# A two-layer cross-attention kernel: the turns over the batch written out in sequence, with constant waits, in place of hardware loops

## The chip, the cores and the metric

One core of one Trainium2 chip runs the whole program. Its engines are TensorE (PE, with its weight loads shown apart as PEld), VectorE (DVE), ScalarE (ACT), GpSimd (POOL) and SyncE (SP, which only issues transfers here). Each has an instruction stream of its own, and they meet through semaphores. The metric is the time of one execution on the device, in microseconds (us); of several executions the median is taken.

## The reference

`x` is 8 batches of 512 tokens by 512 features, the context `ctx` 8 times 120 by 512. Two layers follow each other, each a gated cross-attention and a gated feed-forward part:

```python
x = x + jnp.tanh(g_xattn[0]) * _L0_xattn_ref(_layernorm(x), ctx, ctx, ...)   # 16 heads, top-12 of 120 keys, softmax
x = x + jnp.tanh(g_ffn[0])   * _L0_ffn_ref(_layernorm(x), w1, b1, w2, b2)    # expert b for batch b, 512 -> 2048 -> 512, gelu
x = x + jnp.tanh(g_xattn[1]) * _L1_xattn_ref(_layernorm(x), ctx, itok, ...)  # low-rank q and kv, rotary, window of 3 keys
x = x + jnp.tanh(g_ffn[1])   * _L1_ffn_ref(_layernorm(x), ...)               # ternary weights, low-rank side path, relu squared
```

All of it is in float32; the kernel splits every float32 operand of a matmul into a high and a low float16 part and takes three products (`product`, L478 and L1369).

## The kernel before, in words

`layer0` (L98) and `layer1` (L841) run one after the other, with a barrier between them and the tensor `mid` in HBM as what the first hands to the second. Each layer gives every engine a function `turn`, which holds one batch's attention (batch `b`) woven together with the feed-forward part of the batch before (`c`). Layer 0 also weaves in the context of the batch after (`nxt`). With eight batches this makes nine turns: the first has no `c`, the last has no `b`. Each turn reads and writes the same tiles in SBUF and banks in PSUM. Only the batch number differs, which stands in two places: in the addresses of the transfers between HBM and SBUF, and in the values that the semaphore waits compare with. `Signal.at` (L72) computes such a value as `b * per + (n + 1)`, and `wait` (L93) hands it to the engine.

The order of the turns is set by a function `turns` in each layer (L223, L1172), which every engine calls with its own `turn`; SP in layer 1 has its loop at L1193. In layer 0 turn 0, turn 7 and turn 8 are written out in sequence, and turns 1 to 6 are the body of a hardware loop `eng.Fori(0, B - 2)`. In layer 1 turn 0 and turn 8 are written out, and turns 1 to 7 are the body of `eng.Fori(0, B - 1)`. Inside such a loop `c` is not a number but a register, so `s.at(b, n)` becomes arithmetic on a register of the engine, done ahead of the wait. At the end of the body each engine counts, compares and jumps back. The trace shows these as instructions of lines L226, L1175 and L1193 (the loops) and L95 (the waits). A jump is taken five times in layer 0 and six times in layer 1, on each engine; after the last pass the engine falls through into the next turn.

Layer 0 at the border of two turns: PE ends turn `b` with the last transpose of the normalised residual (L500) and the last product of the feed-forward part of `c` (L619). DVE adds that to the residual `xb` (L794), ACT stores `xb` to `mid` (L468) and comes to its jump. The next turn begins with the first hidden tile on PE (L480, which waits for DVE's `res2`), while ACT and DVE split the next weight tiles into their parts `w1x0`, `w1x1`, `w1x2` (ACT L367, DVE L702). The first transposes of the next batch (L500 on `xn`) follow after the third hidden tile.

Layer 1 at the border: PE ends with the last transpose of the residual (L1391), ACT copies it (L1262), DVE forms its low part (L1640). The next turn begins on PE with the transposes of the next context `cx` (L1401), which wait for its load by SP (L1184) and for an earlier low part. Then come the low-rank products into `bU` (L1371), which wait for DVE's last low part, then the first hidden tile with its low-rank end (L1452). Later in the turn four projections of the queries follow the feed-forward part, with ACT, DVE and POOL between them, and then sixteen steps of attention: transposes of `qk` (L1514), scores (L1371 to L1373 into `bS`), softmax on DVE, POOL and ACT, transposes of the weights `ex` (L1560), and the products with the values (L1573).

Of the kernel before, what the change touches and what calls it, by code (L numbers as in the profile page):

```python
# [15 lines left out]
B = 8  # L16
# [76 lines left out]
def wait(eng, s, b, n):  # L93

    eng.wait_ge(s.sem, s.at(b, n))  # L95


def layer0(nc, io):  # L98
# [6 lines left out]
    with ExitStack() as ctx:  # L105
# [117 lines left out]
        def turns(eng, turn):  # L223

            turn(0, None, 1)
            with eng.Fori(0, B - 2) as c:  # L226
                turn(c + 1, c, c + 2)
            turn(B - 1, B - 2, None)
            turn(None, B - 1, None)

        @block.sync
        def _(sp):
# [5 lines left out]
            def turn(b, c, nxt):  # L238
# [37 lines left out]
                if b is not None:  # L276

                    load_w1(b, 0)
                    load_w1(b, 1)

            turns(sp, turn)

        @block.gpsimd
        def _(pool):
# [23 lines left out]
            def turn(b, c, nxt):  # L308
# [16 lines left out]
                if b is not None:  # L325
                    for k in range(STATIONS):
# [5 lines left out]
                        if (r - RES_AT) % 4 == 0 and 0 <= (r - RES_AT) // 4 < NT:  # L332
                            power(NT + (r - RES_AT) // 4)

            turns(pool, turn)

        @block.scalar
        def _(act):
# [11 lines left out]
            def turn(b, c, nxt):  # L350
# [115 lines left out]
                if c is not None:  # L466
                    wait(act, res2, c, NT)
                    act.dma_start(mid_v[c], xb[:]).then_inc(x_out.sem, 16)  # L468

            turns(act, turn)  # L470
            act.wait_ge(x_out.sem, B * 16 + 1)

# [368 lines left out]
def layer1(nc, io):  # L841
# [8 lines left out]
    with ExitStack() as ctx:  # L850
# [78 lines left out]
        with ExitStack() as sctx:  # L929
# [39 lines left out]
            @block.sync  # L969
            def _(sp):  # L970
                for n in range(NS + NTERN):
                    if n >= NB:

                        last = n - NB
                        if last < NS:
                            sp.wait_ge(s_lo, last + 1)
                        else:
                            sp.wait_ge(s_round, last + 1 - NS)
                    if n < NS:
                        src, rows, cols, _ = SPLIT[n]  # L980
                        if n < 2:
                            dst = stage[n][:, 0:cols].rearrange("p (k n) -> p k n", k=NK)
                            src = src.rearrange("(k p) n -> p k n", p=P)
                        else:
                            dst = stage[n % NB][0:rows, 0:cols]
                        sp.dma_start(dst, src).then_inc(s_ld[n % NB], 16)
                    else:
                        c = n - NS
                        if c < 4:
                            src = io["L1_ffn_w_fc"][c * 4 * P:(c + 1) * 4 * P, :].rearrange("(m p) n -> p m n", p=P)  # L990
                            sp.dma_start(stage[n % NB].rearrange("p (m n) -> p m n", m=4), src).then_inc(s_ld[n % NB], 16)
                        else:
                            c -= 4
                            sp.dma_start(stage[n % NB], io["L1_ffn_w_proj"][c * P:(c + 1) * P, :]).then_inc(s_ld[n % NB], 16)
# [22 lines left out]
            def _(act):  # L1017
# [3 lines left out]
                for n, (_, rows, cols, dst) in enumerate(SPLIT):  # L1021
                    act.wait_ge(s_ld[n % NB], 16 * (n // NB + 1))
                    nc.scalar.activation(dst[0], stage[n % NB][0:rows, 0:cols], ACT.Copy, scale=WS).then_inc(s_hi, 1)
# [36 lines left out]
            def _(dve):  # L1060
# [7 lines left out]
                for n, (_, rows, cols, dst) in enumerate(SPLIT):  # L1068
                    dve.wait_ge(s_hi, n + 1)
                    vec.scalar_tensor_tensor(dst[1], stage[n % NB][0:rows, 0:cols], WS, dst[0], ALU.mult, ALU.subtract)\  # L1070
                        .then_inc(s_lo, 1)
# [100 lines left out]
        def turns(eng, turn):  # L1172

            turn(0, None)
            with eng.Fori(0, B - 1) as c:  # L1175
                turn(c + 1, c)
            turn(None, B - 1)

# [2 lines left out]
        @block.sync  # L1181
        def _(sp):
            def load(b):
                sp.dma_start(cx[0:KEYS, :], io["ctx_1024"][b]).then_inc(ld_c, 16)  # L1184
                sp.dma_start(xin[:], x_v[b]).then_inc(ld_x, 16)
                sp.dma_start(segi[:], io["seg"][b]).then_inc(ld_s, 16)

            def store(b):
                wait(sp, res2, b, NT)
                sp.dma_start(out_v[b], xo[:]).then_inc(x_out.sem, 16)  # L1190

            load(0)
            with sp.Fori(0, B - 1) as b:  # L1193
                wait(sp, res1, b, NT)
                load(b + 1)
                store(b)
            store(B - 1)
            sp.wait_ge(x_out.sem, B * 16 + 1)

        @block.gpsimd  # L1200
        def _(pool):
            prime(pool, [rstd_done, spread, shifted, roped, res2, x_out])
            def turn(b, c):
# [29 lines left out]
                if b is not None:  # L1233
                    rotate(0)
                    rotate(1)
                    for s in range(S2):
# [10 lines left out]
                        if s - 1 in Y_SLOT:  # L1247
                            power(NT + Y_SLOT.index(s - 1))

            turns(pool, turn)  # L1250

        @block.scalar
        def _(act):
# [3 lines left out]
            def turn(b, c):  # L1257
# [73 lines left out]
                if b is not None:  # L1331
# [4 lines left out]
                    for s in range(S2):  # L1336
# [21 lines left out]
                        if s - 4 in Y_SLOT:  # L1358
                            x_high(NT + Y_SLOT.index(s - 4))

            turns(act, turn)

        @block.tensor
        def _(pe):
# [10 lines left out]
            def turn(b, c):  # L1375
# [155 lines left out]
                if b is not None:  # L1531
# [4 lines left out]
                    for s in range(S2):  # L1536
# [61 lines left out]
                        if s - 3 in Y_SLOT:  # L1598
                            x_transpose(NT + Y_SLOT.index(s - 3))

            turns(pe, turn)

        @block.vector
# [263 lines left out]
```

## Time and profile before

| | |
|---|---|
| three runs, median | 3133.64 us (3131.85, 3133.64, 3140.19) |
| the profiled execution, its own time | 3128.73 us |
| span of that execution, first to last instruction | 3126.9 us, 47807 instructions |
| mean granted TensorE clock over the span | 0.929 of full speed |
| PE / PEld / DVE / ACT / POOL busy, share of the span | 85% / 47% / 59% / 44% / 28% |
| layer 0, setup between, layer 1 | about 0 to 1402 us, 1402 to 1517 us, 1517 to 3127 us |

The span is what the profiler saw between the first and the last instruction; 1.8 us of the profiled execution's time lie around it. Busy shares count work on the engines; arithmetic on registers, waits and jumps belong to the engine's own issuing part (PEldq, ACTq and so on in the rows below) and are not counted as busy. PE's issuing part runs ahead of the array by a number of queued instructions, so a PE record of a jump can lie beside matmuls that are still being worked off.

### The profile page before, as it was taken

The numbers are of one execution on the slowest core, as the hardware profiler recorded it, in microseconds if no ns is written. First come the engines' busy times: TensorE is split into PE (matmuls) and PEld (weight loads), VectorE is DVE, ScalarE is ACT, GpSimd is POOL, SyncE is SP. The second block draws the span as 40 slices with busy tenths as digits, with TensorE's granted clock in tenths as the row PEclk, the third lists the DMA queues.
The fourth block names the chain that finished last, engine by engine and source line by source line (L and its number), as shares of the span: only waits on it lengthen the run. The fifth ranks groups of instructions, "written<-read, shape, count | busy, mean of one in ns | idle before, by whom it ended". The sixth has DMA issues, their size and how long they took to land.

```text
span 3126.9 us, 47807 instructions
## 1 busy us (share of the span) xinstructions
PE 2645.9 (85%) x15456; PEld 1482.0 (47%) x15456; DVE 1857.2 (59%) x4726; ACT 1372.0 (44%) x3155; POOL 891.7 (29%) x1108
## 2 busy tenths in 40 slices
PE   3799998999999999991598879888798888987888
PEld 1545454555545454540364544634446345454453
DVE  4667685858676767534374654745547455474462
ACT  2556564746464647435443323423234232332332
POOL 1707071625343443400130311303113021130220
PEclk8699999999999999995699999999999998998999
DMA  2030303122221313135000000000000000000000
GB/s 81 1 124 16 128 26 102 52 94 59 84 70 65 88 54 96 46 97 188 17 1 17 14 18 14 1 18 14 18 6 9 18 14 18 1 15 18 14 1 14
DMA packets 67008, 135.42 MB, mean 43 GB/s; under 512 B 8137, under 2 KB 9161, under 8 KB 64688
## 3 DMA queue, kind: packets, MB, share of 16 engines
q1 hardware_dynamic: 62032, 123.23, 12.3%
q10 hardware_dynamic: 4224, 8.39, 0.7%
q8 instruction: 150, 2.46, 0.3%
q0 software_dynamic: 480, 0.34, 0.1%
q14 instruction: 122, 1.00, 0.1%
HBM read 106.77 MB, written 16.78 MB: 40 GB/s over the span
## 4 chain that ended last, share of the span: by engine, by line
PE 24%; issue 17%; POOL 5%; DVE 4%; ACT 2%; POOLq 0%; DMA 0%; DVEq 0%
PE l_bS L1466 2%; PE l_bW L1467 2%; PE l_bW L1466 2%; PE l_bS L1467 1%; POOL l_qk L1215 1%; POOL l_qk L1216 1%; PE l_bT L1391 1%; PE l_bW L1371 1%; POOL l_ex L1242 1%; PE l_bW L1372 1%; PE l_bW L1373 1%; DVE l_stat L1623 1%; PE l_bO L1573 1%; PE l_bU L1482 1%; PE l_bT L1371 1%
## 5 line engine op out<-in xcount | busy, mean ns | idle before, releaser
L319 POOL TENSOR_SCALAR ex<-sc,top 128x120 f32<-128x120 f32 x512 | 357.4, 714 | 366.4 <-DVE top L764 326.3
L413 ACT ACTIVATE ex<-ex,nb 128x120 f32<-128x120 f32 x512 | 195.7, 383 | 76.1 <-POOL ex L323 73.9
L1242 POOL TENSOR_TENSOR l_ex<-l_sc,l_smax 128x480 f32<-128x480 f32 x128 | 126.3, 986 | 332.2 <-DVE l_smax L1784 331.2
L480 PE MATMUL bM<-w2xh,hxh 128*128 128x512 f16 x512 | 200.9, 392 | 0.0
L481 PE MATMUL bM<-w2xl,hxh 128*128 128x512 f16 x512 | 200.7, 392 | 0.0
L482 PE MATMUL bM<-w2xh,hxl 128*128 128x512 f16 x512 | 199.9, 390 | 0.0
L1319 ACT ACTIVATE l_qkth<-l_bT 128x512 f16<-128x512 f32 x128 | 76.4, 597 | 273.5 <-PE l_bT L1514 273.5
L1206 POOL TENSOR_TENSOR l_rstd<-l_vare,l_half 128x1 f32<-128x1 f32 x64 | 41.4, 647 | 492.2 <-DVE l_vare L1627 492.2
L323 POOL TENSOR_TENSOR ex<-ex,sc 128x480 f32<-128x480 f32 x128 | 155.8, 1217 | 10.7
L311 POOL TENSOR_TENSOR rstd<-vare,half 128x1 f32<-128x1 f32 x64 | 42.1, 658 | 368.2 <-DVE vare L679 368.2
L559 PE MATMUL bP<-ident,ex 128*120 128x128 f32 x512 | 85.1, 293 | 59.3 <-ACT ex L413 29.7
L401 ACT ACTIVATE sc<-bS 128x480 f32<-128x480 f32 x128 | 72.7, 568 | 134.0 <-PE bS L482 133.7
L761 DVE MATCH_REPLACE8 rep<-top,sc 128x120 f32<-128x120 f32 x512 | 131.3, 268 | 0.1
L1724 DVE TENSOR_TENSOR l_qktl<-l_bT,l_qkth 128x512 f16<-128x512 f32 x128 | 87.9, 687 | 68.0 <-ACT l_qkth L1319 67.9
L1371 PE MATMUL l_bW<-l_owh,l_aoth 128*128 128x512 f16 x256 | 101.6, 397 | 31.1 <-DVE l_xr L1803 31.1
L1514 PE MATMUL l_bT<-l_ident,l_qk 128*128 128x128 f32 x512 | 83.4, 287 | 48.8 <-POOL l_qk L1216 33.8
L789 DVE TENSOR_TENSOR hxl<-hp,hxh 128x512 f16<-128x512 f32 x128 | 93.8, 733 | 48.1 <-ACT hxh L377 48.1
L1717 DVE TENSOR_TENSOR l_rm<-l_bU,l_trig 128x512 f32<-128x512 f32 x128 | 82.2, 683 | 67.0 <-PE l_bU L1504 65.8
L1707 DVE CAST l_hx1h<-l_rl 128x512 f16<-128x512 f32 x64 | 27.3, 427 | 158.8 <-ACT l_rl L1304 158.8
L1226 POOL COPY l_kch<-l_kch 64x1800 f16<-64x1800 f16 x8 | 13.4, 1681 | 362.2 <-DVE l_kcl L1688 362.2
L1707 DVE CAST l_hx0h<-l_rl 128x512 f16<-128x512 f32 x64 | 34.1, 534 | 138.8 <-ACT l_rl L1304 138.8
L764 DVE MAX8 top<-rep 128x8 f32<-128x120 f32 x512 | 108.2, 273 | 13.8
(416 smaller groups left out, 8002.6 us busy)
## 6 DMA issues: line engine op xcount, KB each, us to landing
w1r<-w SPq DMA_DIRECT2D x128, 256.0 KB, 2.7
w2r<-w SPq DMA_DIRECT2D x128, 256.0 KB, 2.7
xin<-x SPq DMA_DIRECT2D x8, 1024.0 KB, 5.7
xb<-xr SPq DMA_DIRECT2D x8, 1024.0 KB, 4.8
mid<-xb ACTq DMA_DIRECT2D x8, 1024.0 KB, 4.8
l_xin<-mid SPq DMA_DIRECT2D x8, 1024.0 KB, 5.8
out<-l_xo SPq DMA_DIRECT2D x8, 1024.0 KB, 4.3
l_xo<-L_ffn_w_fc SPq DMA_DIRECT2D x2, 1024.0 KB, 6.3
```

The lines of the kernel that those rows point to most:

```text
L319: ins = nc.gpsimd.tensor_scalar(ex[i % 2][:, j, :], sc[i % NSC][:, j, :], top2[i % NSC][:, j, TOP - 9:TOP - 8], LOWEST, ALU.is_lt, ALU.mult)
L323: nc.gpsimd.tensor_tensor(ex[i % 2][:], ex[i % 2][:], sc[i % NSC][:], ALU.add).then_inc(cut_done.sem, 1)
L413: ins = nc.scalar.activation(ex[i % 2][:, j, :], ex[i % 2][:, j, :], ACT.Exp, bias=nb[:, i % 2, j:j + 1], scale=EXP0, accum_out=rsum[:, i ...
L480: mm(out, lhs(0), rhs(0), start=(k == 0), stop=False)
L481: mm(out, lhs(0), rhs(1), start=False, stop=False)
L482: return mm(out, lhs(1), rhs(0), start=False, stop=(k == n - 1))
L761: ins = vec.match_replace(rep[:, j, :], top1[s % NSC][:, j, :], sc[s % NSC][:, j, :], LOWEST)
L764: ins = vec.max(top2[s % NSC][:, j, :], rep[:, j, :])
L1242: nc.gpsimd.tensor_tensor(ex[s % 3][:], sc[s % 2][:], smax[:, s % 2, :].unsqueeze(2).to_broadcast([P, HG, KEYS]), ALU.subtract)\
L1371: mm(out, lhs(0), rhs(0), start=(k == 0), stop=False)
L1466: mm(bM[m % 2][:], w, xtb[0][:, k, :], start=(k == 0), stop=False)
L1467: mm(bM[m % 2][:], w, xtb[1][:, k, :], start=False, stop=False)
```

## The change

In each layer the loop over the inner turns becomes a Python loop, which writes the same turns out one behind the other. `c` is then a number, so that waits compare with constants and transfers have constant addresses. Nothing within a turn changes: the same tiles, the same order of the work, the same semaphores and the same values to wait for. Every engine gets the nine turns of both layers in sequence, with no register arithmetic for waits and no jump.

```diff
@@ -223,7 +223,7 @@
         def turns(eng, turn):
 
             turn(0, None, 1)
-            with eng.Fori(0, B - 2) as c:
+            for c in range(B - 2):
                 turn(c + 1, c, c + 2)
             turn(B - 1, B - 2, None)
             turn(None, B - 1, None)
@@ -1172,7 +1172,7 @@
         def turns(eng, turn):
 
             turn(0, None)
-            with eng.Fori(0, B - 1) as c:
+            for c in range(B - 1):
                 turn(c + 1, c)
             turn(None, B - 1)
 
@@ -1190,7 +1190,7 @@
                 sp.dma_start(out_v[b], xo[:]).then_inc(x_out.sem, 16)
 
             load(0)
-            with sp.Fori(0, B - 1) as b:
+            for b in range(B - 1):
                 wait(sp, res1, b, NT)
                 load(b + 1)
                 store(b)
```

## Rows read from the trace of the kernel before

**Rows 1.** Instructions of the loops' lines: PE's jump, min/median/max ns

```profile
L226 PEldq COMPARE_BRANCH  x6: 83/3332/3732, 331.4 to 1156.5; - x6
...
L1175 PEldq COMPARE_BRANCH  x7: 82/5397/5556, 1852.0 to 3046.3; - x7
```

**Rows 2.** Waits, longest first: us in total, times, longest us

```profile
ACT w1x1h L367 <- issue: 31.8, 5, 6.5
...
PEld l_bT L1401 <- issue: 30.8, 6, 5.5
```

**Rows 3.** Timeline of PE, layer 1, from turn 0 into turn 1

```profile
1657.42 0.66 PE L1391 MATMUL l_bT<-l_ident,l_xn 128*128 128x128 f32 x4 [2.82 <-DVE l_xn L1633]
1658.23 1.06 PE L1401 MATMUL l_bT<-l_ident,l_cx 120*128 120x120 f32 x4 [0.16 <-DMA l_cx<-ctx]
1659.49 0.59 PE L1371 MATMUL l_bU<-l_xtbh,l_vwh 128*16 128x512 f16 x1 [0.20 <-DVE l_xtbl L1640]
...
1668.00 0.39 PE L1452 MATMUL l_bS<-l_lrz,l_lru 96*128 96x512 f16 x1 [1.25 <-DVE l_lrz L1701]
```

**Rows 4.** The same at the first and the last jump of layer 1

```profile
1851.93 0.66 PE L1391 MATMUL l_bT<-l_ident,l_xn 128*128 128x128 f32 x4 [2.82 <-DVE l_xn L1633]
1857.72 1.06 PE L1401 MATMUL l_bT<-l_ident,l_cx 120*128 120x120 f32 x4 [5.13 <-issue]
...
1868.29 0.39 PE L1452 MATMUL l_bS<-l_lrz,l_lru 96*128 96x512 f16 x1 [1.26 <-DVE l_lrz L1701]
...
2846.17 1.11 PE L1391 MATMUL l_bT<-l_ident,l_xn 128*128 128x128 f32 x4 [2.82 <-DVE l_xn L1633]
...
2861.98 0.39 PE L1452 MATMUL l_bS<-l_lrz,l_lru 96*128 96x512 f16 x1 [1.26 <-DVE l_lrz L1701]
```

**Rows 5.** Windows of these borders: us, busy PE PEld DVE ACT POOL, clock, DMA

```profile
1657.00:1668.00 11.00, 8.97 (x42) 3.73 (x43) 3.70 (x7) 2.61 (x5) 0.00 (x0) 0.84 0.31 106
...
2846.00:2862.00 16.00, 10.04 (x43) 4.21 (x44) 3.47 (x7) 2.61 (x5) 0.00 (x0) 0.68 0.21 70
```

**Rows 6.** The loop's line in layer 0 at the last jump, ACT

```profile
L226 ACTq COMPARE_BRANCH  x1: 45/45/45, 999.6 to 999.6; - x1
...
L226 ACTq FUSED_REGOPS  x1: 50/50/50, 1003.8 to 1003.8; - x1
```

**Rows 7.** Timeline of PE, layer 0: first jump, last jump, fall-through into turn 7

```profile
334.12 0.38 PE L619 MATMUL bM<-b2w,upper 128*128 128x512 f16 x1
...
350.35 0.49 PE L500 MATMUL bT<-ident,xn 128*128 128x128 f32 x3
...
996.17 0.38 PE L619 MATMUL bM<-b2w,upper 128*128 128x512 f16 x1
...
1010.51 0.49 PE L500 MATMUL bT<-ident,xn 128*128 128x128 f32 x3
...
1159.18 0.38 PE L619 MATMUL bM<-b2w,upper 128*128 128x512 f16 x1
...
1171.61 0.60 PE L500 MATMUL bT<-ident,xn 128*128 128x128 f32 x4
```

**Rows 8.** Timeline of PE, layer 0: third output product of turns 6 and 7

```profile
1136.75 0.38 PE L588 MATMUL bY<-bow,upper 128*128 128x512 f16 x1
...
1297.66 0.38 PE L588 MATMUL bY<-bow,upper 128*128 128x512 f16 x1
```

**Rows 9.** Windows of layer 1's attention in turns 0 and 2

```profile
1559.90:1634.00 74.10, 66.57 (x562) 47.80 (x562) 58.21 (x97) 32.94 (x60) 25.94 (x31) 1.00 0.00 1
1950.30:2025.50 75.20, 66.49 (x562) 47.69 (x562) 58.05 (x97) 31.67 (x59) 25.93 (x31) 1.00 0.01 5
```

**Rows 10.** Instructions of the waits' line (L95): PE's register arithmetic

```profile
L95 PEldq ALU_OP  x617: 32/32/39, 172.0 to 3013.5; - x155
```

**Rows 11.** Windows of layer 1's projections in turns 3 and 2

```profile
2129.40:2148.40 19.00, 15.12 (x50) 4.70 (x48) 8.02 (x19) 3.10 (x5) 6.34 (x6) 0.76 0.15 56
1934.40:1950.40 16.00, 12.12 (x52) 4.39 (x49) 8.02 (x19) 3.10 (x5) 6.31 (x6) 1.00 0.13 51
```

**Rows 12.** The loop's line in layer 1 at the last jump, POOL

```profile
L1175 POOLq COMPARE_BRANCH  x1: 45/45/45, 2845.0 to 2845.0; - x1
L1175 POOLq FUSED_REGOPS  x1: 59/59/59, 2845.2 to 2845.2; - x1
```

## The prediction

> **What bounds the kernel now.** I first read the profile's page: PE is the busiest engine, yet a sixth of the chain that ended last is "issue", time for which no wait on other work is found. The change touches only what the engines' issuing parts do, so I next asked what the loops' own lines cost. PE's jump back takes a median of 3332 ns in layer 0 and 5397 ns in layer 1, while the pass that falls through takes 82 or 83 ns [rows 1]. A jump is therefore not dear as an instruction; what is dear is to go on at the target. Then the view of waits says where that time meets the work: ACT stands idle before its weight split w1x1 five times, and PE before the context's transposes six times, both with nothing but issue to wait for [rows 2]. Five and six are the numbers of jumps taken. The other idle times named "issue" are short and many and belong to no jump.
>
> The timeline then gives the price of a border between two turns. Layer 1 has one border where the program simply runs on, from turn 0 into the loop's first pass, and six with a jump. Where it runs on, PE comes from the last transpose (L1391) to the low-rank product that closes the first hidden tile (L1452) in 1668.00 - 1657.42 = 10.58 us [rows 3]. At the first jump that is 1868.29 - 1851.93 = 16.36, at the last 2861.98 - 2846.17 = 15.81; the six lie between 15.73 and 16.63 with a mean of 16.09 [rows 4]. The idle time of some 5 us also brings the clock down: the mean granted clock is 0.68 in the window at the jump, against 0.84 where it runs on, the levels being 1.2 and 2.4 GHz [rows 5].
>
> In layer 0 the same measure, from the last feed-forward product (L619) to the next batch's first transpose (L500), is 350.35 - 334.12 = 16.23 us at the first jump, 1010.51 - 996.17 = 14.34 at the last, and 1171.61 - 1159.18 = 12.43 where the loop falls through into turn 7 [rows 7]. PE's own jump costs little there: the first one lasts from 331.4 for 3.7 us [rows 1], and the matmul at 334.12 [rows 7] is worked off from the queue meanwhile. It is ACT that is late: it jumps at 999.6 and has its next instruction at 1003.8 [rows 6], and behind that stands w1x1, then DVE's low part of it, then PE's second hidden tile.
>
> **The change, part by part.**
> *Layer 1's jumps go.* Six borders become like the one that runs on: 6 x (16.09 - 10.58) = 33.1 us. PE is the engine that sets the end there, and the hidden tiles after L1452 depend on it, so all of it counts. With the first and last jump as ends, it is 31 to 35. What is late next is seen at the border that runs on: PE waits 0.16 us for the load of cx and 0.20 for DVE's last low part [rows 3].
>
> *Layer 0's jumps go.* The five borders hold 16.23, 17.23, 14.38, 14.34 and 14.34 us, of which [rows 7] show the first and the last; over 12.43 each that is 14.4 us in all. The last three give 1.9 each, and if the surplus of the first two had another cause, the sum would be 5 x 1.9 = 9.6. I take 14.4, because in those two the second low stretch of the clock directly follows the gap that ACT's jump leaves.
>
> *Register arithmetic before waits goes.* PE has 617 such operations of 32 ns [rows 10], the others similar ones. Turn 0 of layer 1 is already without them. From the first transpose of qk to the last of ex it takes 74.1 us for 562 matmuls, turn 2 takes 75.2 for the same 562, both at full clock [rows 9]. That is 1.1 us in each of 7 turns, 7.7 us. It could also come from turn 0 having no feed-forward part before it, so the low end is 0. Outside the attention PE's queue is mostly full and I count nothing; scaled by length, the 66 us of hidden tiles would give at most 1 us in each turn, 7 in all. In layer 0, turn 7 is written out and turn 6 is not: 1297.66 - 1171.61 = 126.05 against 1136.75 - 1010.51 = 126.24 us [rows 7, 8]. That is 0.2 in each of 6 turns, 1.2 us.
>
> *Constant addresses for transfers, no counters.* SP runs ahead of the work or waits for it, and saves a few register operations before each transfer. Beside the waits that cover them I count 0.
>
> *Straight code is added* on every engine. Turn 7's pace, just shown, says that it costs nothing; the rival below prices the contrary.
>
> *The clock's low stretches move.* In layer 1's projections some turns fall to a mean granted clock of 0.76 and take 19.0 us, others stay at 1.00 and take 16.0 [rows 11]. Five of the seven loop turns are of the slow kind. The gaps that precede this stay in the code, but turns that begin earlier meet them otherwise. All five gone would give 15 us, two more would cost 6; I take 0 and keep both ends.
>
> The jump's price is also where the Trainium skill speaks against this change. The rows give 5397 ns for a taken jump and 82 for one not taken. "Advanced Engine Details and Errata", section Control Flow Timing, puts a compare-and-branch at about 108 ns. By that figure, an estimate, eleven jumps would be worth about 1.2 us and the sum would shrink to the register arithmetic; the trace's own records disagree with it for a taken jump.
>
> Sum: 33.1 + 14.4 + 7.7 + 1.2 = 56.4 us. The profiled execution took 3128.7, so its like would take 3072.3. The median of the runs shown is 4.9 above it, which I carry over: 3077 us. With all low ends the gain is 31 + 9.6 + 0 + 0 - 6 = 35; with all high ends 35 + 14.4 + 7.7 + 1.2 + 7 + 15 = 80.
>
> **The rivals.**
> *Only layer 1's jumps pay.* In layer 0 the first hidden tile waits for DVE's xb whether or not there is a jump, and the register arithmetic may be covered by other waits, as it nearly is in layer 0 now. Then 33 us go and the time is 3101. Against it stands that the fall-through border is 1.9 us shorter than the three best with a jump. Chance 0.10.
>
> *The jump is not what is paid for.* The long records might be time in which the engine would have waited anyway, so that the border stays as it is and only register arithmetic of 8.9 us goes: 3125, which is within 0.3%. That is also how it would come out by the figure of the Trainium skill's "Advanced Engine Details and Errata", section Control Flow Timing, just named. Against it: nothing else releases PE or ACT at these places [rows 2], and the border without a jump is 5.5 us shorter. Chance 0.05.
>
> *Slower: code that stays within reach now has to be brought in.* POOL's first instruction after its jump comes 0.2 us later [rows 12], so its body, unlike ACT's in layer 0, is still at hand; written out, it is new code in every turn. If each of the 16 turns in which POOL serves an attention then held one wait like ACT's, 1003.8 - 999.6 = 4.2 us [rows 6], and it lay on POOL's part of the softmax chain, that would cost 67 us, and the time would be 3133.6 - 56.4 + 67 = 3144. It decides from 14 such waits on the path (56.4 / 4.2). Against it: turns 7 of layer 0 and 0 of layer 1 are straight on POOL too, and are as fast or faster [rows 7, 8, 9]. Chance 0.03.
>
> **How the numbers follow.** The forecast has 0.82, the rivals 0.10, 0.05 and 0.03. The predicted time is the forecast's, 3077. The range takes the high ends of the terms, 3133.6 - 80 = 3054, and on the other side the low ends (3099) and the first rival (3101): 3054 to 3102. A measurement of this kernel can tell about 0.3%, 9 us, from no change. The forecast and the first rival are faster by more: 0.92. The second rival is the same, 0.05; the third is slower, 0.03.
>
> **What would show it.** Right: lines L226, L1175 and L1193 have no instruction left, and L95 no arithmetic. PE waits before L1401 for the load of cx and for under half a microsecond; L1391 to L1452 takes about 10.6 us at all seven borders, with a mean clock over 0.8. ACT's wait before w1x1 is no longer "issue", and L619 to L500 takes about 12.4 us. Layer 1's attention takes 74.1 us where the clock is full. Wrong on the jumps: the borders keep 16 and 14 us under another wait's name. Wrong on straight code: idle times of 3 us and more by "issue" on POOL, ACT or SP in the middle of a turn. Wrong on the clock alone: borders as forecast, but the share of turns with slow projections far from five in seven.

## The result, and the profile after the change

| | before | after |
|---|---|---|
| median, same chip | 3132.74 us (3130.07 to 3140.19) | 3091.18 us (3079.21, 3081.5, 3100.86, 3113.39) |
| ratio | | 0.9861, 95% interval 0.983 to 0.9892 |
| profiled execution, its own time | 3128.73 us | 3079.21 us |
| end of layer 0 (last L619) in that execution | 1401.9 us | 1374.6 us |

The change is faster by 41.6 us; 56.4 were forecast. The time lies in the range of 3054 to 3102. One thing has no counterpart before: the four executions of the changed kernel lie 34 us apart, those of the old one 10.

The page of the profile after, its busy shares, granted clock, chain and instruction queues:

```profile
span 3077.4 us, 44423 instructions
PE 2646.5 (86%) x15456; PEld 1490.7 (48%) x15456; DVE 1850.0 (60%) x4726; ACT 1371.7 (45%) x3155; POOL 892.9 (29%) x1108
PEclk8699999999999999995699999999999998999999
q8 instruction: 125, 2.05, 0.3%
q14 instruction: 97, 0.79, 0.1%
PE 38%; DVE 6%; issue 3%; ACT 2%; POOL 1%; DMA 0%; POOLq 0%; DVEq 0%
```

The program executes 3384 instructions fewer, and its queues of kind "instruction" move 125 and 97 packets, against 150 and 122 before. The sixth of the chain that was "issue" is down to 3%, and PE stands in its place. The waits of line 95 by engine, against the 617 operations on PE's registers in [rows 10]:

```profile
L95 ACTq EVENT_SEMAPHORE  x1111: 17/17/38, 79.5 to 3060.8; - x186
L95 PEldq EVENT_SEMAPHORE  x1029: 51/51/5549, 30.5 to 2989.7; - x172
L95 DVEq EVENT_SEMAPHORE  x457: 21/21/50, 32.3 to 3061.9; - x153
L95 POOLq EVENT_SEMAPHORE  x160: 17/43/43, 1529.5 to 2961.0; - x160
```

No register operation is left, and lines 226 and 1175, the jumps of [rows 1, 6, 12], have no instruction at all. What ACT's weight split waits for now, in the groups by line (after the second bar: idle time before the group, and what ended it):

```profile
L367 ACT ACTIVATE w1x1h<-w1r 128x512 f16<-128x512 f32 x40 | 25.1, 628 | 12.8 <-DVE xb L794 12.8
```

and in the view of waits the largest that are still for "issue" on PE and on POOL:

```profile
PE l_bT L1514 <- issue: 30.3, 40, 1.2
...
POOL ex L319 <- issue: 21.8, 37, 1.1
```

Of the 31.8 us of "issue" before w1x1 [rows 2] nothing is left: those splits wait for DVE's `xb`, real work. L1401 has gone from the waits for "issue" but for 0.4 us. On POOL, ACT and SP no such wait in the middle of a turn is longer than the 1.1 us of the row for `ex`, and that one stood before the change as well, if smaller:

```profile
POOL ex L319 <- issue: 5.2, 13, 1.0
```

POOL's idle time before `ex` has not grown with it (354.8 us in all, against 366.4). Now the borders. Timeline of PE after: first and last inner border of layer 0, then two borders of layer 1.

```profile
329.92 0.38 PE L619 MATMUL bM<-b2w,upper 128*128 128x512 f16 x1
...
342.35 0.60 PE L500 MATMUL bT<-ident,xn 128*128 128x128 f32 x4
...
972.12 0.38 PE L619 MATMUL bM<-b2w,upper 128*128 128x512 f16 x1
...
984.55 0.60 PE L500 MATMUL bT<-ident,xn 128*128 128x128 f32 x4
...
1821.28 0.72 PE L1391 MATMUL l_bT<-l_ident,l_xn 128*128 128x128 f32 x4 [2.82 <-DVE l_xn L1633]
1821.96 1.04 PE L1401 MATMUL l_bT<-l_ident,l_cx 120*128 120x120 f32 x4
...
1831.79 0.47 PE L1452 MATMUL l_bS<-l_lrz,l_lru 96*128 96x512 f16 x1 [1.26 <-DVE l_lrz L1701]
...
2600.20 1.11 PE L1391 MATMUL l_bT<-l_ident,l_xn 128*128 128x128 f32 x4 [2.82 <-DVE l_xn L1633]
2601.10 1.01 PE L1401 MATMUL l_bT<-l_ident,l_cx 120*128 120x120 f32 x4
...
2612.26 0.39 PE L1452 MATMUL l_bS<-l_lrz,l_lru 96*128 96x512 f16 x1 [1.25 <-DVE l_lrz L1701]
```

In layer 0 the borders take 12.43 us, all six of them, where [rows 7] had 16.23 and 14.34. In layer 1 the 5.13 us before L1401 [rows 4] are gone everywhere. The border takes 10.51 in one turn and 12.06 in another, though both run the same instructions. The windows of these two turns show where they part. Columns as in [rows 5]; for each turn the border, the projections, the attention and the rest up to the next border. The last row is one inner turn of layer 0.

```profile
1821.30:1831.80 10.50, 8.83 (x43) 3.73 (x43) 3.26 (x6) 2.61 (x5) 0.00 (x0) 0.84 0.25 92
...
1897.90:1916.00 18.10, 14.13 (x50) 4.61 (x48) 8.03 (x19) 3.10 (x5) 6.29 (x6) 0.85 0.15 58
1916.00:1990.50 74.50, 66.76 (x562) 48.00 (x562) 58.13 (x97) 31.66 (x59) 25.92 (x31) 0.99 0.01 1
1990.50:2012.30 21.80, 15.33 (x90) 8.96 (x88) 11.78 (x25) 3.47 (x6) 1.65 (x3) 1.00 0.06 16
...
2600.20:2612.30 12.10, 10.23 (x43) 4.45 (x44) 3.32 (x6) 2.61 (x5) 0.00 (x0) 0.73 0.22 81
...
2678.00:2695.00 17.00, 13.04 (x51) 4.48 (x49) 8.02 (x19) 3.10 (x5) 6.30 (x6) 0.92 0.16 62
2695.00:2773.20 78.20, 70.59 (x561) 50.26 (x561) 58.10 (x97) 31.66 (x59) 25.92 (x31) 0.93 0.01 1
2773.20:2798.20 25.00, 18.54 (x90) 9.73 (x88) 11.83 (x25) 3.47 (x6) 1.64 (x3) 0.86 0.05 13
...
663.40:811.50 148.10, 140.52 (x802) 79.50 (x801) 106.96 (x362) 89.00 (x255) 67.86 (x86) 0.99 0.21 61
```

The counts and the work of DVE, ACT and POOL are the same; only the clock differs. The first turn takes 191.0 us in all, the second 198.0, and the whole difference lies in stretches where the granted clock is at 1.2 GHz: some of the attention, its end and the border. In the profiled execution two of the seven turns with a feed-forward part and an attention take 191.0, two about 195, three 198.0. A turn with a 5 us jump in it took 195 to 202 before. So layer 1 lost its jumps, and its seven turns gain only 22.9 us, where the terms for them had 40.8; the experiments ask why.

### The profile page after: what moved, and what is told of

Its sections match the earlier page's. It is cut to its first block, busy times and chain, and to the rows that moved or that the text cites. A ratio compares the mean times of both kernels' runs of the same rounds, so it can differ in the third digit from the quotient of the medians.

```text
span 3077.4 us, 44423 instructions
## 1 busy us (share of the span) xinstructions
PE 2646.5 (86%) x15456; PEld 1490.7 (48%) x15456; DVE 1850.0 (60%) x4726; ACT 1371.7 (45%) x3155; POOL 892.9 (29%) x1108
## 4 chain that ended last, share of the span: by engine, by line
PE 38%; DVE 6%; issue 3%; ACT 2%; POOL 1%; DMA 0%; POOLq 0%; DVEq 0%
PE l_bT L1514 2%; PE l_bW L1371 2%; PE l_bW L1466 2%; PE l_bW L1467 2%; PE l_bW L1373 2%; PE l_bW L1372 2%; PE l_bS L1466 2%; PE l_bU L1371 2%; PE l_bS L1467 2%; PE l_bO L1573 2%; PE l_bP L1560 1%; PE l_bU L1504 1%; PE l_bU L1372 1%; PE l_bU L1373 1%; PE l_bT L1391 1%
## 5 line engine op out<-in xcount | busy, mean ns | idle before, releaser
L319 POOL TENSOR_SCALAR ex<-sc,top 128x120 f32<-128x120 f32 x512 | 358.3, 716 | 354.8 <-DVE top L764 324.6
L1707 DVE CAST l_hx1h<-l_rl 128x512 f16<-128x512 f32 x64 | 27.3, 426 | 159.5 <-ACT l_rl L1304 159.4
```

The lines of the kernel that those rows point to most:

```text
L319: ins = nc.gpsimd.tensor_scalar(ex[i % 2][:, j, :], sc[i % NSC][:, j, :], top2[i % NSC][:, j, TOP - 9:TOP - 8], LOWEST, ALU.is_lt, ALU.mult)
```

## The experiments

Two theories went in. **Theory J**: what is paid for is the engines' restart after a jump, PE's in layer 1 and ACT's in layer 0. **Rival R**: what is paid for is the register arithmetic ahead of the waits, and the jump falls in time that would be idle anyway. From the third pair on the question was also the **clock**: whether layer 1 gives time back by falling to 1.2 GHz.

**Each layer alone.** Before, with one layer's loops written out (for the second, SP's loop also):

```diff
-            with eng.Fori(0, B - 2) as c:
+            for c in range(B - 2):
```


> Layer 0 written out, layer 1 with its loops. Theory J (the price is the stall behind a taken jump, on the one engine whose next work the border waits for): the borders of layer 0 (L619 to L500) take 12.4 us each, as in the changed kernel, those of layer 1 keep 15.7 to 16.6; 14 us go by the borders and up to 27 with the low stretches of the clock that the changed kernel no longer has in layer 0, so 3106 to 3119. Rival C (the gain is mostly a matter of where the clock's low stretches fall over the whole program): the time is anywhere between 3090 and 3135 and layer 1's turns differ from those of the kernel before by more than 3 us each.


```diff
-            with eng.Fori(0, B - 1) as c:
+            for c in range(B - 1):
```


> Layer 1 written out, layer 0 with its loop. Theory J: layer 1's borders (L1391 to L1452) fall to 10.5 to 12.2 us, layer 0's stay at 14.3 to 17.2; 23 to 33 us go, 3100 to 3110. The two halves (this run and the one with layer 0 alone) add up to the whole change's 42 us within 10. Rival C: they do not add up, or the borders change in the layer that was left alone.

Layer 0 alone gives 3090.87 us, a ratio of 0.987 (0.9823 to 0.9918). Layer 1 alone gives 3121.79, 0.9958 (0.9933 to 0.9983). Both missed theory J's ranges, in opposite directions: the part worth 15.6 in the forecast gives 42, the part worth 41 gives 11. Their sum is 52.9 us, 11 more than the whole change, so the halves don't add up, which is what rival C expected. The borders did about what was forecast in both (12.43 in layer 0; 11.9 to 12.1 in layer 1 where the jumps were). What misses is elsewhere. From here on, time at 1.2 GHz in layer 1 is summed over its seven turns, from L1391 to L1391, and in layer 0 from batch 1's first transpose (L500) to the last L619. In the first kernel's profile layer 0 ends 28.6 us earlier than before, and layer 1, whose code is unchanged, gains another 17 in its turns, with 106 us at 1.2 GHz against 143. In the second's, layer 1's turns come down by only 15 us in all, four of the seven to 198.0 or above, with 161 us at 1.2 GHz.

**One engine in each layer, and all the others.** Only ACT is written out in layer 0 and only PE in layer 1; the second kernel is the converse.

```diff
-        def turns(eng, turn):
+        def turns(eng, turn, straight=False):
...
+            if straight:
+                for c in range(B - 2):
+                    turn(c + 1, c, c + 2)
+            else:
+                with eng.Fori(0, B - 2) as c:
+                    turn(c + 1, c, c + 2)
...
-            turns(act, turn)
+            turns(act, turn, True)
```


> One engine written out in each layer: ACT in layer 0, PE in layer 1; all others keep their loops and register waits. Theory J: the borders are as short as in the changed kernel, 12.4 us in layer 0 and 10.5 to 12.2 in layer 1, though DVE still stalls about 3 us behind its own jump; the time lies within 10 us of the changed kernel's, 3080 to 3101. Rival N (the next engine's stall takes over: DVE in both layers, PE in layer 0): layer 1's border keeps 13 us or more, layer 0's 14 or more, and less than half the gain is left, 3112 or more.

> The complement: everything written out but ACT in layer 0 and PE in layer 1, which keep their loops. Theory J: the borders stay as before, 14.3 us or more in layer 0 and 15.7 or more in layer 1, and at most 9 us go by the register arithmetic on the other engines: 3124 to 3135. Rival R (arithmetic on registers before the waits carries a good part): 15 us or more go with the borders unchanged, 3118 or less.

The two engines alone give 3083.85 us, 0.9849 (0.9808 to 0.989), as much as the whole change. All the others together give 3124.95, 0.9965 (0.9943 to 0.9987). With ACT alone straight, layer 0's borders are 12.36 us; with everything but ACT they stay at 14.3 to 17. With PE alone, layer 1's are 10.5 to 12.2; with everything but PE 15.8 to 16.1 after each jump. The same border of layer 0 in the two kernels (four lines further down in their source):

```profile
973.42 0.38 PE L623 MATMUL bM<-b2w,upper 128*128 128x512 f16 x1
...
985.78 0.60 PE L504 MATMUL bT<-ident,xn 128*128 128x128 f32 x4
...
993.66 0.38 PE L623 MATMUL bM<-b2w,upper 128*128 128x512 f16 x1
...
1010.71 0.60 PE L504 MATMUL bT<-ident,xn 128*128 128x128 f32 x4
```

So the engines that the prediction named are the ones. The pair doesn't tell jump from arithmetic, since both go on those engines, but it tells whose arithmetic counts. From batch 1's first transpose to the last L619 layer 0 takes 1219.4 us before and 1192.8 after the change, 1198.0 with ACT alone straight and 1219.6 with all but ACT straight: in layer 0 what the loop costs is ACT's, and the register operations that the other engines keep cost 5 us at most.

**Registers without a jump.** The changed kernel with `c` in a register again, set from a constant at each turn; so the arithmetic is back and no engine jumps (SP in layer 1 stays constant). Layer 1's edit, to which layer 0's corresponds:

```diff
-            for c in range(B - 1):
-                turn(c + 1, c)
+            with eng.register() as r:
+                for k in range(B - 1):
+                    eng.reg_mov(r, k)
+                    c = eng.snap(r, min_val=0, max_val=B - 2)
+                    turn(c + 1, c)
```


> The changed kernel's straight code without any jump, but every wait and address of the inner turns computed from a register again (SP's loop in layer 1 stays written out). Theory J: borders as in the changed kernel, 12.4 us in layer 0 and 10.5 to 12.2 in layer 1; layer 0's turns longer by 0 to 0.6 us, layer 1's attention at full clock by 0.5 to 1.1; the time lies within 10 us of the changed kernel's median of 3091. Rival R (the register arithmetic is a good part of the gain): 15 us or more of the gain are lost, 3106 or more.

3099.92 us, 0.9897 (0.9857 to 0.9937): 9 above the change, but neither kernel's clock is held, and the profile shows two things at once. Layer 1's borders are 10.5 to 10.6 us, so without a jump the border is short whatever the arithmetic: rival R is wrong there. Layer 0, though, ends at 1395.0, 20 us later than after the change, and layer 1's turns take 194 to 195. Of the 20, 8 are there already at batch 1's first transpose (189.9 us against 181.8), behind turn 0, whose waits use no register, and the next kernel is 7 late there with no register in layer 0 (188.7). That leaves 12 in layer 0, so the arithmetic isn't small either.

**A short jump.** The changed kernel with an empty loop of two passes on PE ahead of each inner turn of layer 1:

```diff
             for c in range(B - 1):
+                if eng is nc.tensor:
+                    with eng.Fori(0, 2):
+                        eng.nop(nofuse=True)
                 turn(c + 1, c)
```


> The changed kernel, with a loop of two passes over an empty instruction on PE at each of layer 1's seven borders: one taken jump each, whose target is a few instructions back. Theory J says that a taken jump costs little where its target is still at hand: under 0.5 us at a border, 10.5 to 12.7 us from L1391 to L1452, and PE's jump record under 200 ns. Rival B (each taken jump costs PE 5 us, wherever it goes): borders of 15.5 us or more, 33 us more in all than with the changed kernel.

Instructions of the empty loop's line, min/median/max ns:

```profile
L1177 PEldq COMPARE_BRANCH  x14: 76/142/363, 1641.1 to 2829.4; - x14
```

Seven of these 14 jump back and take 207 to 363 ns, the seven that fall through 76, against 5397 for the jump to the start of a turn [rows 1]. The border takes 12.05 to 12.08 us in all seven turns, where rival B had 15.5 or more (the lines stand three further down in this kernel):

```profile
2036.94 1.11 PE L1394 MATMUL l_bT<-l_ident,l_xn 128*128 128x128 f32 x4 [2.82 <-DVE l_xn L1636]
...
2048.99 0.39 PE L1455 MATMUL l_bS<-l_lrz,l_lru 96*128 96x512 f16 x1 [1.26 <-DVE l_lrz L1704]
```

The same instruction is cheap when its target is near. What costs is a far target. "Runtime: NRT & Kernel Launch" of the Trainium skill, section Instruction fetch mechanics, says that a taken branch to a target outside the instructions at hand has to fetch it before execution goes on; these two records agree.

The trace of before shows the fetch itself. Its DMA queues while PE's first jump of layer 1 lasts (1852.0 to 1857.4), then over as long a stretch at the border that runs on (1657.5 to 1662.9):

```profile
q1 hardware_dynamic: 653, 1.01, 56.1%
q8 instruction: 1, 0.02, 1.2%
q14 instruction: 1, 0.01, 0.4%
...
q1 hardware_dynamic: 642, 0.99, 52.3%
```

In that trace 27 taken jumps leave their engine without its next instruction for 2.8 to 5.6 us (PE and DVE in both layers, ACT in layer 0), and in each of these times an instruction queue starts a packet of 8 or 16 KB. The other 28 go on after 0.2 to 0.3 us (POOL, SP, and ACT in layer 1), and none has such a packet; nor has any of the empty loop's. All 55 go back to the start of their loop's body, and the bodies with a stall have 336 instructions or more on their engine, the others 219 or fewer.

The kernel with the empty loop takes 3100.47 us, 0.9871 (0.9837 to 0.9905). In the profiled execution, the slowest of its four (3091.11 to 3109.85), layer 0's turns are as after the change, and all seven turns of layer 1 take 198.0, none 191.0. A jump of a third of a microsecond can't cost 7 us; three turns of the changed kernel take the same 198.0 without one, so it is the clock's pattern.

**The clock held.** The changed kernel with 19 matmuls in each turn of layer 1 whose results nothing reads, between the projections and after the first transpose of the queries:

```diff
+                    def fill(bank, n):
+                        for _ in range(n):
+                            mm(bank[:], kuw[0][:, 0:P], kuw[0][:, 0:512], start=True, stop=True)
+
                     for n in range(4):
                         project(n)
+                        fill(bT[1], (5, 3, 5, 3, 5)[n])
                     q_transpose(0)
+                    fill(bT[1], (5, 3, 5, 3, 5)[4])
                     q_transpose(1)
```


> The changed kernel with 19 matmuls of 128x512 put into layer 1's projections in each of 8 turns, where PE waits for ACT and DVE (0.69 to 1.5 us each); their results go to a bank that is free there and are never read. Theory C (low stretches of the clock that follow PE's gaps take back layer 1's gain): the projections hold full clock, L1452's last to L1514's first takes 16 us or less and the attention 74 to 75.5 in all turns, against 17 and 78.2 in the changed kernel's slow turns; 3 to 4 us go in each slow turn, 10 to 25 in all, 3066 to 3081. Rival D (the low stretches are not tied to these gaps, or come at the next gap instead): no gain, and if the added work does not fit the gaps up to 19 x 0.215 = 4 us more in each turn, 3091 to 3124.

Then the same with 8 more ahead of the last output product and 10 ahead of the last transpose of the weights:

```diff
+                        if s == Y_SLOT[NT - 1]:
+                            fill(bP, 8)
...
+                        if s == S2 - 2:
+                            fill(bP, 10)
```


> As the run before, and in addition 8 such matmuls ahead of the last output product and 10 ahead of the last transpose of each turn of layer 1, where PE waits 2.16 and 2.82 us. Theory C: from the last transpose of ex to the last of the residual it takes 21.8 us in all turns, against 25.0 in the changed kernel's slow ones; all inner turns of layer 1 take 191 us or less, against up to 198, and 3040 to 3062 is reached, below both kernels, with less spread between runs than the changed kernel's 34 us. Rival D: the tail keeps 23 to 25 us in part of the turns, or the added work lengthens it by up to 18 x 0.215 = 3.9 us each.

The first takes 3052.15 us, 0.9727 (0.9701 to 0.9753), and its five executions lie within 0.8 us. The second takes 3036.45, 0.9683 (0.9656 to 0.971). The kernel before took 3136.9 beside them, on another chip than the changed kernel's. Adding work takes 39 and 55 us off the changed kernel's 3091.18. Both gain more than theory C had. Windows of one turn of the first (border, projections, attention, rest):

```profile
2014.10:2024.60 10.50, 8.64 (x42) 3.79 (x42) 3.27 (x6) 2.61 (x5) 0.00 (x0) 0.84 0.26 94
...
2090.70:2107.97 17.27, 15.43 (x67) 5.88 (x66) 8.58 (x20) 3.10 (x5) 6.35 (x6) 1.00 0.16 61
2107.97:2181.93 73.96, 67.28 (x566) 48.08 (x565) 57.56 (x97) 31.70 (x59) 25.95 (x31) 1.00 0.01 1
2181.93:2205.43 23.50, 17.03 (x89) 9.36 (x88) 11.79 (x25) 3.48 (x6) 1.65 (x3) 0.93 0.06 12
```

and of the second (border, attention, rest):

```profile
2009.46:2019.08 9.62, 7.55 (x43) 3.28 (x43) 3.20 (x6) 2.61 (x5) 0.00 (x0) 1.00 0.28 102
...
2102.05:2176.01 73.96, 67.29 (x567) 48.09 (x565) 57.56 (x97) 31.66 (x59) 25.94 (x31) 1.00 0.01 1
2176.01:2197.81 21.80, 19.23 (x107) 10.66 (x106) 11.79 (x25) 3.47 (x6) 1.65 (x3) 1.00 0.07 16
```

With the projections filled, the clock stays at 2.4 GHz through them and the attention behind them, and every turn takes 191, though the projections take 17.3 us and not the 16 or less that theory C had. With the end filled too, most turns take 188.3 and the border 9.61. The stretches at 1.2 GHz in layer 1 fall from 154 us after the change to 61 and 14. So the idle gaps between the projections, which the change leaves as they are, took the time back.

**The change with the projections filled on both sides.** The 19 matmuls were put into three more kernels: the one before, the one with only layer 0 written out, and the one with registers and no jump. A fourth kernel tried another spread of the fill: 5 ahead of the first projection, then 3, 6, 3, 6, none before the second transpose, with the end filled.

> The kernel before, with both loops, and the 19 added matmuls in layer 1's projections. With layer 1's clock held after the projections, theory J puts the whole change at 5 to 6 us for each of layer 1's six jumps, 0.5 to 1.1 for the register arithmetic of each of its seven inner turns and 14 to 27 in layer 0, 48 to 70 us: this kernel takes 3100 to 3122 where its straight twin took 3052.2. Rival S (layer 1's jumps are worth only the 11 us that the run with layer 1 alone showed, whatever the clock does): 3077 to 3092.

> Layer 0 written out, layer 1 with its loops, and the same added matmuls. Against the twin with both layers straight (3052.2) this is layer 1's part at a clock that is held; against the run with both loops it is layer 0's. Theory J: layer 1's part is 6 x 5 to 5.6 for the jumps and 4 to 8 for the arithmetic, so 3086 to 3094, and layer 0's 14 to 27. Rival S: layer 1's part stays near 11, 3059 to 3068.

> Straight code without jumps, register arithmetic before every wait of the inner turns, and the same added matmuls. Against the twin with constants (3052.2) this is the price of the register arithmetic alone. Theory J: 0.5 to 1.1 us in each inner turn of layer 1 and 0.2 to 1 in layer 0, 5 to 14 in all, 3057 to 3066. Rival R (the arithmetic is a good part of the gain; the earlier run without the added matmuls had layer 0 at 1395 us instead of 1375): 20 us or more, 3072 or more.

> Written out, with the added matmuls fitted to the gaps: 5 ahead of the first projection (into a bank free there), then 3, 6, 3 and 6 behind the four, none before the second transpose, and the 8 and 10 at the turn's end. Theory C: L1452's last to L1514's first falls from 17.3 to 16 us or less with the clock held, 1 us or more in each of 7 turns, 3024 to 3032. Rival D (the clock falls again where fewer matmuls stand at the end of the projections): attention over 75 us in part of the turns, 3036 or more.

| with the 19 matmuls | us | ratio to the kernel before |
|---|---|---|
| loops in both layers | 3127.8 | 0.997 (0.9953 to 0.9986) |
| only layer 0 written out | 3095.22 | 0.9872 (0.9845 to 0.9899) |
| registers, no jump | 3095.33 | 0.9868 (0.9846 to 0.989) |
| written out | 3052.15 | 0.9727 (0.9701 to 0.9753) |

The last row is from another chip; the kernel before took 3136.9 us there and 3138.39 beside the other three. The other spread of the fill gave 3038.82 us, 0.9687 (0.9668 to 0.9706), no better than 3036.45 and short of what it was expected to give: the projections still take 17.3 us.

The table's first three times lie above what Theory J had for them, and the first two above rival S too. With the projections filled the change is worth 3127.8 - 3052.15 = 75.7 us, not 41.6; the two chips differ by some 1.5 us. Layer 1's part is 3095.22 - 3052.15 = 43.1, layer 0's 3127.8 - 3095.22 = 32.6. The arithmetic alone is 3095.33 - 3052.15 = 43.2, far above what Theory J had for it and what rival R expected (20 us or more), and the jumps alone 3127.8 - 3095.33 = 32.5. Windows of one turn with only layer 0 written out (border, attention; layer 1 has its loops):

```profile
2022.91:2039.16 16.25, 10.13 (x42) 3.99 (x42) 3.28 (x6) 2.61 (x5) 0.00 (x0) 0.68 0.18 64
...
2122.15:2197.21 75.06, 67.45 (x567) 48.08 (x566) 57.56 (x97) 31.66 (x59) 25.94 (x31) 1.00 0.00 1
```

and with registers and no jump (border and attention in layer 1; then a long and a short turn of layer 0):

```profile
2040.14:2052.31 12.17, 10.29 (x43) 4.45 (x43) 3.29 (x6) 2.61 (x5) 0.00 (x0) 0.72 0.22 82
...
2135.51:2210.60 75.09, 67.45 (x566) 48.08 (x565) 57.57 (x97) 31.70 (x59) 25.98 (x31) 1.00 0.01 1
...
346.69:499.60 152.91, 145.29 (x802) 81.22 (x801) 108.33 (x364) 89.07 (x255) 68.09 (x86) 0.96 0.21 61
673.00:821.57 148.57, 140.96 (x802) 79.23 (x801) 108.13 (x364) 89.05 (x255) 68.23 (x86) 0.99 0.20 61
```

In that kernel PE again has 617 register operations in line 95, as in [rows 10]. The attention at full clock takes 75.06 with loops, 75.09 with registers alone and 73.96 with constants: 1.1 us a turn, and it is the arithmetic, not the jump. Nearly all of it is PE's own: among turns with 1.2 us at 1.2 GHz in their attention, it takes 74.46 after the change, 74.67 with PE alone straight and 75.57 before. That is 7.7 of the 43.2. Most of the rest comes with more time at 1.2 GHz. In layer 0, which has no fill, that is 72 us against 44, and the turns take 148.6 to 153 us, against 148.1; the two rows show the clock of the one and the other. In layer 1 it is 92 against 61.

Layer 1's seven turns, from L1391 to L1391, summed by stretch from the profiled executions (us):

| stretch | before | after | with the 19: loops in layer 1 | with the 19: written out |
|---|---|---|---|---|
| borders | 107.1 | 80.0 | 110.7 | 78.6 |
| hidden tiles | 463.2 | 461.2 | 460.6 | 461.5 |
| projections | 125.7 | 122.4 | 120.3 | 120.8 |
| attention | 530.5 | 537.0 | 525.4 | 517.7 |
| rest | 162.3 | 165.3 | 164.3 | 159.4 |
| sum | 1388.8 | 1365.9 | 1381.3 | 1338.1 |

Between the first two columns the borders gain 27.1 us, and the attention and the rest lose 9.5. Between the last two the borders gain 32.1, the attention 7.7 and the rest 4.9, and nothing that counts is given back.

## Why the prediction was right, and where its sizes were off

*Layer 1's jumps, 33.1.* Right in place and cause: PE alone written out brings it, a near jump costs next to nothing, and with the projections filled the borders gain 32.1, although three of the seven still take 12.2 there. What the jump does to the clock is to prolong its fall: it falls 0.7 us behind the start of L1391 at the border that runs on too, but for 3.4 us in place of 10.2. As measured in the changed kernel it was 27.1, because four of the seven borders meet a lower clock (0.73 in the window shown) and take about 12.1 rather than 10.5. The forecast that all seven would take about 10.6, with a clock over 0.8, failed in those four.

*Layer 0's jumps, 14.4.* Exact in the borders, 12.43 at each, and ACT is the engine. With ACT's loop but everything else straight they stay at 14.3 to 17, with registers and no jump they are 11.1 to 12.8.

*Register arithmetic, 7.7 + 1.2.* The 1.1 us in each attention is shown. The term is nevertheless too small for the arithmetic as a whole: without a jump, putting it back costs 43 us in the filled kernel. The error was to price it only by what the trace of before shows at full clock. In layer 0 the same turns run more often at 1.2 GHz with the arithmetic in them, and the step that compared turn 6 with turn 7 could not see that. This part has a limit: the code set from constants into registers isn't the loops' own (its six inner turns of layer 0 take 911 us from the first L500 to L619, the loops' 900), so the split between arithmetic and jump is rougher than their sum. Why these turns of layer 0 fall to the lower clock wasn't settled; no fill was tried there.

*The clock's low stretches, 0.* This is the term that was wrong. It was right that the change could shift them either way, and the ends were +15 and -6. In layer 0 they shrank from 72 to 44 us: that layer ended 27.3 us earlier in the profiled execution, where its terms had 15.6. In layer 1 they grew from 143 to 154 although six idle times of 5 us had gone, and they moved: in the borders, where PE is idle for part of the time, they fell from 64 to 37 us, in the attention and the rest, where it works, they rose from 34 to 79. Its turns gained 22.9 where the terms had 33.1 + 7.7 = 40.8. The prediction's own sign of this came true: no projection is of the kinds of 16.0 and 19.0 us in [rows 11], all take 17.0 to 18.1. With the projections filled, layer 1 gained 43.2 by the table's last two columns, near the 40.8. So the sum of layer 1's terms was right, and its shortfall is the clock. The split comes out otherwise: in the kernel with registers and no jump the seven turns take 1361.6 us, so the jumps give 19.7 and the arithmetic 23.5. At the borders the jumps do give 31.7; without them, but with the arithmetic, time at 1.2 GHz in the hidden tiles and the attention takes part of it back. As medians go the loss is larger, since the profiled execution was the fastest of four. That the total came near the forecast is in part luck: in the profiled executions layer 0 gained 11.7 us more than its terms and layer 1 17.9 less.

*Straight code, 0.* Right: no wait for "issue" in the middle of a turn comes near 3 us on POOL, ACT or SP; POOL's before `ex` are more, but of 1.1 us at most. The slower rival falls with it. *Only layer 1's jumps pay*: false, layer 0 ends 28.6 us earlier when it alone is written out. *The jump is not what is paid for*: false for these jumps, and true for a near one. The Trainium skill's figure of about 108 ns for a compare-and-branch ("Advanced Engine Details and Errata", section Control Flow Timing) lies between the 76 to 83 ns of a fall-through on PE and the 207 to 363 of a jump to a near target; the 5397 of the far jump is outside it.

What stays open is what puts a turn of layer 1 into the 191 us or the 198 us pattern. The two have the same instructions. In the profiled execution with the empty loop all seven are in the one of 198, but it was the slowest of four, so whether the loop did this isn't shown.

## What to carry to other kernels

Price a hardware loop by the engine that restarts last at the jump's target and by the border between turns that has no jump, and count the register arithmetic apart from it. Where PE idles briefly within a turn, removing a stall elsewhere may only move the stretches at 1.2 GHz: sum them by stage before forecasting, and see what a few unread matmuls in the gaps give. Here those were worth more than the change: written out and filled at both places, 3036.45 us against 3091.18 and 3132.74, the fastest version found.

## What was not expected of the hardware

- The same compare-and-branch on PE takes 76 ns where it falls through, 207 to 363 to a near target and 5.4 us to a far one. Jumps back over a whole loop body take 0.2 to 0.3 us to the next instruction on engines whose body has 15 to 219 instructions, and 2.8 to 5.6 where it has 336 or more, with an instruction packet on the DMA queues each time.
- A turn of the same instructions takes 191.0 or 198.0 us, or a time between, and executions of the changed kernel spread over 34 us, of the one with its projections filled over 0.8 (over 7.7 with the end filled as well).
- With the loops in place the same 19 matmuls leave the time nearly alone (0.997); with straight code they are worth 39 us. Layer 1's stretches at 1.2 GHz come to 96 us in the one and to 61 in the other; a border with a jump still stands at a clock of 0.68 in the window above.
